# Attention block with feed-forward: the first chunk's output projection moved into the last pair's groups, and two down projections reordered

**Trace summary.** One profiled execution on the slowest core, in us unless ns is written; L12 is line 12 of the kernel. 1 busy time (PEld: TensorE's weight loads), 2 busy tenths in 40 slices (PEclk: granted clock), 3 DMA queues, 4 the chain that ended last, 5 costly groups with the idle time before them and its releaser, 6 DMA issues.

```text
span 2194.3 us, 38908 instructions
## 1 busy us (share of the span) xinstructions
PE 2071.4 (94%) x15488; PEld 1311.8 (60%) x15488; DVE 1547.7 (71%) x2181; ACT 915.0 (42%) x1262; POOL 1399.4 (64%) x1206
## 2 busy tenths in 40 slices
PE   6889999999999999899999999999999989899997
PEld 5555555555555555555555555555555545788986
DVE  6677767677778776767777777777777763666654
ACT  4534444444344444344444444443443444434432
POOL 2467777777787866587778787878787868000000
PEclk9999999999999999999999999999999999899999
DMA  6412121212111122122121212121212131222200
GB/s 207 141 35 63 39 64 39 64 40 63 35 49 44 52 64 63 57 60 68 44 59 43 60 43 60 44 59 30 55 29 59 25 121 54 70 99 75 98 10 29
DMA packets 116155, 132.25 MB, mean 60 GB/s; under 512 B 15249, under 2 KB 71185, under 8 KB 115729
## 3 DMA queue, kind: packets, MB, share of 16 engines
q1 hardware_dynamic: 115984, 129.92, 20.1%
HBM read 56.47 MB, written 39.85 MB: 44 GB/s over the span
## 4 chain that ended last, share of the span: by engine, by line
PE 65%; DVE 22%; DMA 4%; issue 4%; SPq 3%; ACT 1%; POOL 1%; ACTq 0%; DVEq 0%
PE o_ps L1256 14%; DVE mpart L872 8%; PE m_ps L1195 8%; PE s_ps L1216 5%; PE s_ps L1220 4%; PE s_ps L1222 4%; PE s_ps L1218 4%; DMA rot<-qr 4%; SPq L385 3%; PE x_ps L1150 3%; DVE qc L899 3%; PE x_ps L1238 2%; PE x_ps L1263 2%; PE x_ps L1152 2%; PE x_ps L1151 2%
## 5 line engine op out<-in xcount | busy, mean ns | idle before, releaser
L560 POOL TENSOR_TENSOR acc<-acc,pt 128x512 f32<-128x512 f32 (+3 forms) x1024 | 1197.7, 1202 | 206.2 <-ACT pt L614 205.9
L614 ACT ACTIVATE pt<-s_ps 128x1024 f32<-128x1024 f32 (+3 forms) x640 | 544.2, 895 | 687.8 <-PE s_ps L1222 332.3
L872 DVE TENSOR_REDUCE mpart<-m_ps 128x2 f32<-128x1024 f32 (+2 forms) x576 | 625.0, 1085 | 290.4 <-PE m_ps L1195 208.1
L1256 PE MATMUL o_ps<-pt,v 128*64 128x512 f32 (+3 forms) x2560 | 536.6, 540 | 0.0
L1195 PE MATMUL m_ps<-qk 64*128 64x512 f32 (+3 forms) x1280 | 287.9, 446 | 56.9 <-DVE mpart L872 51.4
L1195 PEld LDWEIGHTS m_ps<-qk 64*128 64x128 f32 x1280 | 120.4, 184 | 361.8 <-DVE mpart L872 212.5
L1256 PEld LDWEIGHTS o_ps<-pt,v 128*64 128x64 f32 x2560 | 158.9, 136 | 221.4 <-issue 201.3
L555 POOL TENSOR_TENSOR acc<-pt 128x512 f32<-128x512 f32 (+1 forms) x128 | 166.4, 1321 | 159.7 <-ACT pt L614 159.7
L1216 PE MATMUL s_ps<-qk 64*128 64x512 f32 (+3 forms) x1280 | 252.9, 391 | 0.0
L1222 PE MATMUL s_ps<-aux,ones_r 64*128 64x512 f32 (+3 forms) x1280 | 234.2, 362 | 0.0
L1220 PE MATMUL s_ps<-qk 64*128 64x512 f32 (+3 forms) x1280 | 234.1, 362 | 0.0
(11 more groups left out here) (168 smaller groups left out, 2886.2 us busy)
## 6 DMA issues: line engine op xcount, KB each, us to landing
rot<-qr SPq DMA_DIRECT2D x512, 64.0 KB, 2.0
attn<-o_sum SPq DMA_DIRECT2D x64, 256.0 KB, 2.3
o_raw<-attn SPq DMA_DIRECT2D x8, 2048.0 KB, 8.9
v<-v_far SPq DMA_DIRECT2D x16, 768.0 KB, 5.4
v_far<-v_part SPq DMA_DIRECT2D x48, 256.0 KB, 2.0
w_raw<-in_wqkv SPq DMA_DIRECT2D x34, 128.0 KB, 5.0
v_far<-v SPq DMA_DIRECT2D x16, 256.0 KB, 2.5
v<-v_far SPq DMA_DIRECT2D x16, 256.0 KB, 4.8
```

Source lines behind the costliest of these rows:

```text
L560: nc.gpsimd.tensor_tensor(sums, sums, probs, ALU.add).then_inc(summed, 1)
L614: nc.scalar.activation(pt[:, u % SLOTS, :, q0:NB], s_ps[:, two:two + 2, q0:NB], ACT.Exp, scale=SCALE)\
L872: nc.vector.tensor_reduce(dst, m_ps[:, :, 0:w], AX.X, ALU.max, negate=True).then_inc(maxed, 1)
L1256: last = nc.tensor.matmul(o_ps[rows, q0:NB], v[par][:, j, rows], pt[:, u % SLOTS, a, q0:NB], start=(j == 0), stop=(j == n - 1), skip_group ...
```

**Starting point.**

| what | before |
|---|---|
| median of 3 runs | 2203.88 us |
| lowest and highest run | 2197.83 and 2204.17 us |
| the profiled execution's own time | 2196.1 us |
| span of the profiled execution | 2194.3 us |
| PE (TensorE) busy | 2071.4 us, 94% |
| DVE (VectorE) busy | 1547.7 us, 71% |
| POOL (GpSimd) busy | 1399.4 us, 64% |
| ACT (ScalarE) busy | 915.0 us, 42% |

**Reference program.**

```python
hn = layernorm(h) * gamma + beta
q, k, v = hn @ Wq + bq, hn @ Wk + bk, hn @ Wv + bv      # 16 heads of 64
q, k = rope(q), rope(k)
attn = softmax(causal(q @ k.T / 8)) @ v
x = layernorm(h + (attn @ Wo + bo + h))                 # "x1" in the kernel
y = ((silu(x @ wg.T) * (x @ wu.T)) @ wd.T)              # hidden size 768
out = layernorm(x + y)
```

**Change tried.**

- The splits of the first chunk's eight attention slices go from one in each of the groups 12 to 19 to two in each of the groups 12 to 15.
- `project_out(0)` moves from behind the last group into group 17 of the last pair, ahead of that group's `weigh`.
- `h_g` is loaded in group 1 of the last pair instead of behind the last scores; five buffers are declared in another order.
- ScalarE takes `root(0)` ahead of `evict_o` of the last block; VectorE takes `x1_lo(0)` ahead of the last block's sums; TensorE takes `turn_x1(0)` ahead of them. The wait for the last attention store moves from ScalarE ahead of `hidden(0)` to VectorE inside it.
- The down projections of the last two chunks are `ffn_down_early`: tiles 0 and 2 take each hidden piece as it comes, then tiles 1 and 3 follow tile by tile.

```diff
-OUT_SPLIT = {g: range(g - 12, g - 11) for g in range(12, 20)}
+OUT_SPLIT = {g: range(2 * g - 24, 2 * g - 22) for g in range(12, 16)}
+OUT_GROUP = 17
...
                         load_o(0)
+                        load_h(0)
...
             each_pair(sp, pair)
-            sp.wait_ge(scored, 2 * PAIRS * NU)
-            load_h(0)
             store_attn(FINAL, (PAIRS - 1) * P, 1, BLOCKS - 1)
...
             each_pair(act, pair)
-            evict_o(FINAL, BLOCKS - 1)
...
             root(0)
+            evict_o(FINAL, BLOCKS - 1)
             x1_in(0, 0, False)
             act.wait_ge(pv_done, 2 * PAIRS * NG)
             act.wait_ge(r_done, 2 * PAIRS * BLOCKS)
-            act.wait_ge(o_stored, 16 * BLOCKS * 2 * PAIRS + 16)
             hidden(0, 1)
...
-            def hidden(c, ahead):
+            def hidden(c, ahead, first=False):
...
+                    if first and m == MC - 2:
+
+                        dve.wait_ge(o_stored, 16 * BLOCKS * 2 * PAIRS + 16)
...
             first_norm(0, 0)
+            x1_lo(0)
             turn_sums(FINAL, BLOCKS - 1)
             invert(FINAL, BLOCKS - 1)
             divide(FINAL, BLOCKS - 1)
-            x1_lo(0)
-            hidden(0, 1)
+            hidden(0, 1, True)
...
                     some_maxima(ms[2:])
+                    if g == OUT_GROUP and kind is LAST:
+                        pe.wait_ge(maxed, 2 * PAIRS * NM)
+                        pe.wait_ge(c_lo, OC)
+                        project_out(0, o_first)
                     if g > 0:
                         weigh(kind, it, par, g - 1)
...
+            def down_product(t, m):
+                return product(z_ps[:, t * DM:(t + 1) * DM],
+                               [x[:, 512 * m + t * P:512 * m + (t + 1) * P] for x in hid_t],
+                               [x[:, m * DM:(m + 1) * DM] for x in wd_hl], first=(m == 0), last=(m == MC - 1))
...
+            def ffn_down_early(c, halves_done=False):
+
+
+                pe.wait_ge(z_added, c + 1)
+                for m in range(MC):
+                    pe.wait_ge(hid_lo, c * MC + m + 1)
+                    for t in range(0, TG, HALF_TILES):
+                        last = down_product(t, m)
+                for t in range(1, TG, HALF_TILES):
+                    for m in range(MC):
+                        last = down_product(t, m)
+                    if t == TG - 1 or halves_done:
+                        last.then_inc(z_done, 1)
...
                 if ahead:
                     next_out(c)
-                ffn_down(c)
-
-            pe.wait_ge(maxed, 2 * PAIRS * NM)
-            pe.wait_ge(c_lo, OC)
-            project_out(0, o_first)
+                    ffn_down(c)
+                else:
+                    ffn_down_early(c)
+
             weigh(LAST, FINAL, 1, NG - 1)
+            turn_x1(0)
             pe.wait_ge(r_turned, FINAL * BLOCKS + 3)
             sums(FINAL, BLOCKS - 1)
-            turn_x1(0)
             ffn_up(0, True)
...
             ffn_up(CHUNKS - 1)
-            ffn_down(CHUNKS - 1, True)
+            ffn_down_early(CHUNKS - 1, True)
```

More of the change, by code:

```diff
@@ L198, in postln_block_kernel @@
         o_raw = sb("o_raw", [P, OC, 512], F32)
+        h_g = sb("h_g", [P, TG * DM], F32)[:, :]
+        x1_g = sb("x1_g", [P, TG * DM], F32)[:, :]
+        o_t = split_sb("o_t", OC * 512)
         x1_keep1 = sb("x1_keep1", [P, TG * DM], F32)[:, :]
         out_g = sb("out_g", [P, TG * DM], F32)[:, :]
-        o_t = split_sb("o_t", OC * 512)
-        h_g = sb("h_g", [P, TG * DM], F32)[:, :]
-        x1_g = sb("x1_g", [P, TG * DM], F32)[:, :]
         x1_t = split_sb("x1_t", KC * 512)
@@ L1328, in pair, with project_out @@
                     values_piece(g, 1)
+            def project_out(c, src=o_t):
+                for t in range(TG):
+                    for k in range(OC):
+                        last = product(y_ps[:, t * DM:(t + 1) * DM],
+                                       [x[:, 512 * k + t * P:512 * k + (t + 1) * P] for x in src],
+                                       [x[:, k * DM:(k + 1) * DM] for x in wo_hl], first=(k == 0), last=(k == OC - 1))
+                last.then_inc(y_done, 1)
             def project_qk(c):
@@ L1376, in _ @@
             each_pair(pe, pair)
[L1378 to L1384, removed]
             def turn_x1(c):
@@ L1404, in ffn_up, with ffn_down @@
                     last.then_inc(gate_up, 1)
-            def ffn_down(c, halves_done=False):
+            def down_product(t, m):
+                return product(z_ps[:, t * DM:(t + 1) * DM],
+                               [x[:, 512 * m + t * P:512 * m + (t + 1) * P] for x in hid_t],
+                               [x[:, m * DM:(m + 1) * DM] for x in wd_hl], first=(m == 0), last=(m == MC - 1))
+            def ffn_down(c):
                 pe.wait_ge(hid_lo, c * MC + MC)
```

**Effect.** About level: a run takes 0.47% less time than it did.

| | before | changed |
|---|---|---|
| median | 2203.76 us (13 runs) | 2194.13 us (13 runs) |
| lowest and highest | 2197.83 and 2208.23 us | 2187.74 and 2197.92 us |
| ratio to before, 95% interval | | 0.9953 (0.9941 to 0.9966) |
| profiled execution, its own time and its span | 2196.1, 2194.3 us | 2191.51, 2189.7 us |

The medians are 9.6 us apart; the ratio stands for 7.5 to 13 us.

A forecast was written before the change was run, and what follows sets the result against it. TensorE's stream was taken as the bound, held up by the late split and the empty 4.9 us behind the first projection; gate and up 7.8 us earlier passes to the end, giving 2196 us, range 2189.5 to 2200.5.

The forecast's parts named there:

- The projection stands where nothing has drained; the exponentials are delayed, GpSimd starves some 2 us.: Last pair: the projection, about 11.5 us, moves to about 1840; last exponential near 1861, GpSimd starves some 2 us, ends near 1863.
- The feared case: Last pair: the 11.5 us starve GpSimd, its sums end after 1871, gate and up start as before; 2204 us, no chance given.
- Only root and rows are left, transposes near 1864.1, gate and up near 1867.8.: Behind the last exponential: only root and rows remain; transposes near 1864.1 instead of 1871.99, gate and up 7.8 us earlier.
- The two down projections gain nothing.: Last two chunks: the new form still waits for the previous second norm's read of z, behind all hidden pieces; no gain.
- still ahead of the store: Last down projection: first half signalled at three quarters, near 2184.7, before the store that releases VectorE at 2185.1.

**Why the prediction was right, and which term was too small.**

The main cause: TensorE's path behind the last pair became shorter in two places. In the kernel before, TensorE waited 3.33 us for a late split, ran the first chunk's projection in 13.1 us, part of it at half clock, and then stood empty for 4.92 us behind that chunk's norm (add, bias, statistics, root, rows), with 0.51 of its clock afterwards. In the changed kernel the splits are done in time, the projection stands in the last pair's group 17 of 0 to 19, where GpSimd has a backlog, and takes 11.4 us; only root and rows are left behind the last exponential, the gap is 2.15 us, and the clock behind it is 1.00. Gate and up of the first chunk start 9.8 us earlier and run the stretch to the next projection in 16.7 us instead of 18.4; from a common event in the last pair to the end of the span the trace is 11.4 us shorter, and the timed median fell by 9.6 us (ratio 0.9953, interval 0.9941 to 0.9966).

**The sum by parts, from traces counted from that event, one of each kernel.** The kernel before with only the splits moved to groups 12 to 15 is 4.4 us shorter: the 3.3 us wait goes, and the projection takes 11.5 us at full clock instead of about 13. The changed kernel with the projection alone put back behind the last scores is 6.8 us shorter than before. The projection's place gives the last 4.7 us; it is 6.3 us up to the second chunk's projection, and 1.5 us of that was given back because in this trace the third chunk's projection happened to keep its full clock behind a gap of 2.3 us, where in the five other traces it did not. With the projection early but the old order of root, splits, sums and transposes, 4.2 us are lost again. What these parts give is not independent: with the projection late, gate and up start no earlier for the new order (79.9 us behind the event with it and the early load, 79.6 us without); with the projection early they start 2.8 us earlier for it. Timed runs agree in sign and rough size (before less 6.0, less 6.2 and less 9.3 us by their ratios, each within about 3.5 us), but could not by themselves tell 4 us from 5. The early load of the residual rows and the order of the buffers were not tried alone.

**"The projection stands where nothing has drained; the exponentials are delayed, GpSimd starves some 2 us."** Right. The projection took 11.4 us at a clock of 1.00. Moved onto the clock of the trace before (6.85 us taken off), the last exponential ended at 1859.2 (predicted 1861), the last weighing at 1861.0 (1861.7), GpSimd's last addition at 1862.6 (1863). GpSimd was idle for 3.04 us, and nothing on the path waited for it, because the transposes now stand ahead of the sums. The statistics were done at 1857.2 (1856), and nothing waited for them either. The feared case, starvation past 1871, was 8 us away.

**"Only root and rows are left, transposes near 1864.1, gate and up near 1867.8."** The order of events was right, the sizes were not: the transposes came at 1863.2, and gate and up at 1865.8. Three pieces make up the 3.6 us between the forecast 7.8 and the 11.4 of the traces.

- The transposes came 0.9 us early, and that is in part luck. The last exponential ended 1.8 us ahead of the forecast, but the chain behind it (table, root, rows) took 3.95 us where the forecast left 3.1. The normalised rows on VectorE alone took 2.12 us, where they had taken 1.38.
- From the transposes to gate and up it took 2.66 us where the forecast left 3.7, which is near the 3.59 of before. This is the term that gave too small a gain: it still holds the price of the half clock, 0.9 us on the transposes alone. Before, TensorE was empty for 4.92 us there and then had 0.51 of its clock, and the eight transposes took 1.97 us. In the changed kernel the clock stays at 1.00 behind the gap of 2.15 us: transposes 1.09 us, sums 1.08 us.
- For gate and up the prediction counted no gain. They gained 1.8 us more (16.65 us instead of 18.44 to the next projection): before, their first 512-column products stood 0.43 us from start to start, in the changed kernel 0.23.

Both sides were seen twice. The kernel before with only the splits moved has the same 4.92 us gap and 0.50 of the clock behind it; the changed kernel with the old down projections has the same 2.15 us gap and products 0.23 us apart behind it.

The Trainium skill's page "TensorE: Matmul & The Clock Gate", in its part 1 on the HAM clock gate, says that the array's clock follows how busy the array has been of late, with two levels. The traces agree: 0.51, so nearly all at the lower level of 1.2 GHz, behind an almost empty stretch of 4.9 us, and 1.00, 2.4 GHz throughout, behind the gap of 2.15 us. A short gap is no promise of the full clock, though: behind a gap of 2.3 us further on, ahead of the third chunk's projection, the clock was 0.87 in five traces and 1.00 in one.

The root came 1.31 us behind the end of the last exponential, all but 0.03 us of it the table load of 1.28 us. The Trainium skill's page "ScalarE: Activation LUTs", section "What ACT_TABLE_LOAD costs", gives about 1283 ns for the load, as here, and about 1380 ns more for a drain; this trace has no room for the drain, and the measurement decides.

**"The two down projections gain nothing."** Right, and the reason too: with their old form put back the trace is 0.3 us longer, which it is before these projections begin, and the ratio to before is 0.9945 (0.9929 to 0.9962). TensorE's gap ahead of the last but one down projection is 4.26 us with the early form and 4.35 us with the old, ended both times by the second norm's read of z, which VectorE takes behind all the hidden pieces. One detail missed: the first half of the last one was to be signalled near 9.5 us behind the second norm's read, "still ahead of the store". The signal was right, 9.52 us; the store was not. In the trace that the forecast was made from it released VectorE 9.88 us behind that read, but in the two other traces with the old form 9.15 and 8.83 us. So TensorE's signal came last in the changed kernel, and what the early form gives or costs there is within 0.7 us either way.

**The range and the number.** 2196 us was forecast with 2189.5 to 2200.5; 2194.13 us is inside. The interval of the timed runs, 7.5 to 13 us less, holds the forecast 7.8 as well as the 11.4 of the traces; that the gain was put too small is shown by the traces alone.

**What to carry to other kernels.**

Where a long piece of work depends on nothing late, put it where the other engines still have a backlog, and leave only its short dependent tail for the drained stretch; then put that tail first in each engine's order, ahead of work that nobody waits for. When a gap on TensorE shrinks, count the clock as well: what the same matmuls took behind the old gap can be the wrong price behind the new one. And since one gap of 2.3 us cost the clock in five traces and not in the sixth, leave some 1.5 us of room in a comparison of single traces. An "as they come" loop whose first wait is for the buffer gains nothing when that buffer comes free behind all the pieces; look at which wait ends last before moving the others.

**What the runs showed of the hardware.**

- Four `tensor_scalar` of 128x256 on VectorE (the normalised rows) took 2.12 us in the changed kernel, where GpSimd was adding beside most of them, and 1.38 us before, with GpSimd done. All six traces agree: 2.12 us in the two where GpSimd was still adding, 1.38 us in the four where it had ended. A `tensor_scalar` of 128x4 took 1.10 us beside a busy GpSimd (three traces) and 0.17 us beside an idle one (three traces). The row below is of the changed kernel; what the two engines contend for was not tested.

```profile
1867.83 2.12 DVE L1041 TENSOR_SCALAR x_g<-x_g,ln_mv,ln_inv 128x256 f32<-128x256 f32 x4
```

- Behind the same gap, 2.34 or 2.35 us ahead of the third chunk's projection, with the same few matmuls before it, the granted clock over that projection was 0.87 in five traces and 1.00 in one, 13.0 to 13.1 us against 11.6 us.
- The granted clock also moves stretches that no change touches. From VectorE's reciprocal of the sums in group 3 of the last pair to that in group 7 it was 21.97 us in the kernel before and 23.55 us in the changed one, with half-clock matmuls in between (four 128x512 products of the sums took 1.66 us instead of 1.03). The early load of the residual rows does not cause it: three further kernels with this load took 21.98 us, and the kernel before with only the splits moved, without it, 23.61 us.
